# Layer norm of MLP tiles 8 to 11 moved from the attention's first block into the MLP's last group

## What was changed

The rows are cut otherwise: after the MLP the second half is two quarters instead of one half. The chain of tiles 8 to 11 is issued within MLP group 3, up to the moments of `x_res`; its last root and the whole chain of tiles 12 to 15 are in attention's first block. All later parts only have their numbers raised by one.

```diff
+FIRST, SECOND = slice(0, NT // 2), slice(NT // 2, NT)
+THIRD_QUARTER, LAST_QUARTER = slice(NT // 2, NT - TG), slice(NT - TG, NT)
+PARTS = [(None, FIRST), (None, SECOND), (0, FIRST), (0, SECOND)]
+PARTS += [(n, part) for n in (1, 2) for part in (FIRST, THIRD_QUARTER, LAST_QUARTER)]
+PARTS += [(3, FIRST), (3, SECOND)]
...
     def part(self, name, n):
...
+        return PARTS[n + 2 if name == "layer" else n][1]
...
# MLP, ScalarE
                 if g == 3:
                     p.x_stats_act(a, 4)
+                    p.layer_root(a, 3, None)
                 gelu(g, 0)
...
-                if g == 2:
-                    p.layer_scaled(a, 2)
+                if g >= 2:
+                    p.layer_scaled(a, g)
                 gelu(g, 1)
...
# MLP, GpSimd, behind the loop over groups
+            p.layer_added(g, 3)
...
# MLP, VectorE
                 if g == 3:
                     p.x_stats(v, 4)
+                    p.layer_stats(v, 3, None)
                 gelu_high(g)
...
-                if g == 2:
-                    p.row_stats(v, 2)
+                if g >= 2:
+                    p.row_stats(v, g)
+                if g == 3:
+                    p.x_variance(v, 5)
                 out(g)
...
# attention, first block, GpSimd
-                p.layer_added(g, 3)
+                p.layer_added(g, 4)
...
# attention, first block, ScalarE
+                p.x_stats_act(a, 5)
+                p.layer_root(a, 4, None)
                 xt_out(0)
-                p.layer_root(a, 3, None)
+                p.layer_scaled(a, 4)
                 xt_out(1)
-                p.layer_scaled(a, 3)
                 parts(0)
-                p.x_stats_act(a, 5)
                 xt_out(2)
+                p.x_stats_act(a, 6)
                 parts(1)
                 xt_out(3)
                 parts(2)
...
# attention, first block, VectorE
-                p.layer_variance(v, 3, None)
+                p.layer_variance(v, 4, None)
                 normed(0)
-                p.layer_factors(v, 3)
+                p.x_root_inverse(v, 5)
+                p.layer_factors(v, 4)
                 normed(1)
+                normed(2)
...
                 p.link(v, nc.vector.tensor_copy(rows(kl), none), "dve_step")
+                p.row_stats(v, 4)
+                p.x_stats(v, 6)
+                normed(3)
+                parts(0)
+                parts(1)
                 nc.vector.tensor_copy(rows(qm), none)
+                parts(2)
                 nc.vector.tensor_copy(rows(kl)[0:4], p.ones[DQ:DQ + 4, :].unsqueeze(1).to_broadcast([4, NT, P]))
-                p.row_stats(v, 3)
-                p.x_stats(v, 5)
-                normed(2)
-                parts(0)
-                normed(3)
-                for g in range(1, G):
-                    parts(g)
+                parts(3)
```

More of the change, by code:

```diff
@@ L209, in part @@
     def part(self, name, n):
[L211 to L217, removed]
+        return PARTS[n + 2 if name == "layer" else n][1]
     def added(self, n):
-        return NT * (n // 2 if n < 5 else 2 if n < 7 else 3)
+        return NT * PARTS[n + 2][0]
     def half(self, n):
@@ L1538, in _ @@
                         if g:
-                            half = p.part("layer", 3 + g)
+                            half = p.part("layer", 4 + g)
                             p.link(v, nc.vector.scalar_tensor_tensor(den[:, half], den[:, half], LN_EPS, den[:, half],
@@ L1543, in _ @@
                     if (g, kb) == (2, 0):
-                        p.layer_stats(v, 4, p.eps_rows)
+                        p.layer_stats(v, 5, p.eps_rows)
                     if (g, kb) == (2, TG * (g + 1) - 1):
-                        p.row_stats(v, 4)
-                        p.x_stats(v, 6)
-                        p.layer_stats(v, 5, p.eps_rows)
+                        p.row_stats(v, 5)
+                        p.x_stats(v, 7)
+                        p.layer_stats(v, 6, p.eps_rows)
                         for c in range(NT // 2):
                             p.normalise(p.x, p.x4[:, c, :], c).then_inc(p.sem("f_normed"), 1)
-                        p.row_stats(v, 5)
-                        p.x_variance(v, 7)
+                        p.row_stats(v, 6)
+                        p.x_variance(v, 8)
             @block.gpsimd
             def _(g):
-                p.layer_added(g, 4)
                 p.layer_added(g, 5)
+                p.layer_added(g, 6)
             @block.scalar
@@ L1568, in _ @@
                     if (g, kb) == (2, 2):
-                        p.layer_root(a, 4, p.eps_rows)
+                        p.layer_root(a, 5, p.eps_rows)
                     if g == 2 and 3 <= kb < 3 + NT // 4:
-                        p.layer_scaled(a, 4, slice(2 * (kb - 3), 2 * (kb - 3) + 2))
+                        p.layer_scaled(a, 5, slice(2 * (kb - 3), 2 * (kb - 3) + 2))
                     if (g, kb) == (3, 2):
-                        p.x_stats_act(a, 6)
-                        p.layer_root(a, 5, p.eps_rows)
+                        p.x_stats_act(a, 7)
+                        p.layer_root(a, 6, p.eps_rows)
                     if g == 3 and 4 <= kb < 4 + TG:
-                        p.layer_scaled(a, 5, slice(kb - 4, kb - 3))
-                p.x_stats_act(a, 7)
+                        p.layer_scaled(a, 6, slice(kb - 4, kb - 3))
+                p.x_stats_act(a, 8)
 def experts(p, out):
@@ L1674, in xt_out @@
                     nc.scalar.activation(p.xt[:, c % 2, :], pt[:, c % 2, 0:P], ACT.Copy).then_inc(S("f_xt_out"), 1)
-                p.layer_root(a, 6, p.eps_rows)
+                p.layer_root(a, 7, p.eps_rows)
                 xt_out(0)
                 xt_out(1)
-                p.layer_scaled(a, 6)
+                p.layer_scaled(a, 7)
                 for c in range(2, NT // 2):
                     xt_out(c)
-                p.x_stats_act(a, 8)
+                p.x_stats_act(a, 9)
                 for c in range(NT // 2, NT - TG):
@@ L1709, in normed @@
                     p.normalise(p.x, x4[:, c, :], c).then_inc(S("f_normed"), 1)
-                p.layer_variance(v, 6, p.eps_rows)
-                p.x_root_inverse(v, 7)
+                p.layer_variance(v, 7, p.eps_rows)
+                p.x_root_inverse(v, 8)
                 normed(NT // 2)
-                p.layer_factors(v, 6)
+                p.layer_factors(v, 7)
                 for c in range(NT // 2 + 1, NT - TG):
@@ L1721, in _ @@
                 step(nc.vector.tensor_scalar(spare[:], unfilled[:, 0:USED], -1.0, None, ALU.mult))
-                p.row_stats(v, 6)
-                p.x_stats(v, 8)
+                p.row_stats(v, 7)
+                p.x_stats(v, 9)
                 for c in range(NT - TG, NT):
@@ L1789, in _ @@
             def _(g):
-                p.layer_added(g, 6)
+                p.layer_added(g, 7)
         with ExitStack() as b:
@@ L1882, in _ @@
                 for n in range(2):
-                    p.layer_root(a, 7 + n, None)
-                    p.layer_scaled(a, 7 + n, slice(0, NT // 2 - n * len(OUT_BY_DVE)))
+                    p.layer_root(a, 8 + n, None)
+                    p.layer_scaled(a, 8 + n, slice(0, NT // 2 - n * len(OUT_BY_DVE)))
             @block.vector
@@ L1937, in _ @@
                     step(nc.vector.bn_stats(p.st[:, c, :], p.ao[:, c, :]))
-                    p.layer_stats(v, 7 + n, None)
-                v.wait_ge(S("layer_stats"), 9)
+                    p.layer_stats(v, 8 + n, None)
+                v.wait_ge(S("layer_stats"), 10)
                 for c in OUT_BY_DVE:
```

## The computation

```python
def mlp(x):       # weights 128 -> 512 -> 512 -> 512 -> 128
    h = silu(tlin(x, w1, s1)) * tlin(x, w2, s2)
    h = gelu(tlin(h, h1, s)); h = gelu(tlin(h, h2, s))
    return tlin(h, w3, s3)

def attention(X):
    Q, K, V = X @ Wq, X @ Wk, X @ Wv
    scores = where(causal, Q @ K.T, -inf)
    return softmax(scores / sqrt(64)) @ V

x = x + layernorm(mlp(layernorm(x)))
x = x + layernorm(attention(layernorm(x)))
```

## The kernel as it stood

| | us |
|---|---|
| median of three runs | 650.07 (649.62 to 651.41) |
| profiled execution, its own time | 649.43 |
| its span in the profile | 647.6 |
| PE busy, 396 to 404 and 404 to 412 us (MLP's last group) | 7.60 and 7.90 of 8 |
| PE busy, 420 to 428 us (handover) | 1.71 of 8, granted clock 0.73 |
| PE busy, 428 to 440 us | 8.86 of 12, granted clock 0.64 |
| DVE busy, 428 to 440 us | 10.27 of 12 |
| PE busy, 440 to 460 us | 18.82 of 20, granted clock 0.98 |

### One profiled run, no edit

How to read it: one execution, slowest core, us unless ns; L and a number is a source line. 1 busy time by engine, 2 the same in 40 slices (tenths; PEclk the granted TensorE clock), 3 DMA queues, 4 the chain that set the end, 5 groups by cost and what they waited for, 6 DMA issues and landing times. The chain is left out here.

```text
span 647.6 us, 8305 instructions
## 1 busy us (share of the span) xinstructions
PE 515.9 (80%) x2607; PEld 415.6 (64%) x2607; DVE 403.1 (62%) x966; ACT 238.3 (37%) x562; POOL 269.1 (42%) x273
## 2 busy tenths in 40 slices
PE   3966716999999999577899999949879887397840
PEld 2633315888888787455688888726769787297740
DVE  4539986989889998575444625076932525654537
ACT  2772600131221322236422443333046646044433
POOL 0005740778787777346233353131001101267743
PEclk9988857999999999868999999968969995589995
DMA  7000010000000000050000000060000002111222
GB/s 251 2 0 0 0 41 1 2 0 1 1 1 2 0 1 1 1 161 2 0 2 0 0 0 0 1 266 0 1 1 2 1 1 67 45 43 54 52 80 82
DMA packets 17431, 18.86 MB, mean 29 GB/s; under 512 B 4240, under 2 KB 14608, under 8 KB 17008
## 3 DMA queue, kind: packets, MB, share of 16 engines
q1 hardware_dynamic: 15920, 15.36, 7.2%
q0 software_dynamic: 1472, 3.02, 1.7%
HBM read 14.77 MB, written 3.60 MB: 28 GB/s over the span
## 5 line engine op out<-in xcount | busy, mean ns | idle before, releaser
L818 PE MATMUL terms_psum<-x_scaled,scores 128*128 128x256 f32 x512 | 115.7, 380 | 1.2 <-DVE terms L912 1.2
L818 PEld LDWEIGHTS terms_psum<-x_scaled,scores 128*128 128x128 f32 x512 | 95.2, 191 | 13.1 <-issue 1.4
L690 POOL TENSOR_TENSOR x_scaled<-x_heads,source_scale 128x512 f32<-128x512 f32 x62 | 66.9, 1110 | 9.0 <-PEq L138 9.0
L271 POOL TENSOR_TENSOR x_res<-x_res,layer_out 128x128 f32<-128x128 f32 x48 | 22.8, 505 | 107.0 <-ACT layer_out L264 106.9
L1068 PE MATMUL hidden_psum<-hidden_high,mlp_weights_high 128*128 128x512 f32 x128 | 51.8, 404 | 6.7 <-ACT gelu_out L1139 2.6
L1068 PE MATMUL hidden_psum<-hidden_low,mlp_weights_high 128*128 128x512 f32 x128 | 50.4, 394 | 0.0
L1068 PE MATMUL hidden_psum<-hidden_high,mlp_weights_low 128*128 128x512 f32 x128 | 50.4, 394 | 0.0
L885 DVE TENSOR_TENSOR terms<-terms_psum,target_scale 128x768 f32<-128x768 f32 (+1 forms) x32 | 34.7, 1085 | 18.8 <-PE terms_psum L823 18.8
L690 DVE TENSOR_TENSOR x_scaled<-x_heads,scale_psum 128x512 f32<-128x512 f32 x75 | 46.0, 680 | 0.0
L681 POOL TENSOR_TENSOR terms<-terms 128x768 f32<-128x768 f32 x15 | 27.2, 1815 | 45.2 <-DVE terms L885 45.2
L1877 ACT ACTIVATE expert_hidden<-slot_up_psum,slot_vecs 128x128 f32<-128x128 f32 x92 | 26.3, 368 | 45.3 <-PE slot_up_psum L1836 45.3
(11 more groups left out here) (297 smaller groups left out, 1202.3 us busy)
## 6 DMA issues: line engine op xcount, KB each, us to landing
expert_w<-in_ew1T SPq DMA_DIRECT2D x1, 2048.0 KB, 7.8
expert_w<-in_ew2T SPq DMA_DIRECT2D x1, 2048.0 KB, 12.2
x_res<-in_L_attn_x SPq DMA_DIRECT2D x4, 256.0 KB, 3.9
level_mask<-in_level_masks SPq DMA_DIRECT2D x1, 1024.0 KB, 10.3
mlp_late_weights<-in_h1T SPq DMA_DIRECT2D x1, 1024.0 KB, 5.2
mlp_late_weights<-in_h2T SPq DMA_DIRECT2D x1, 1024.0 KB, 8.9
rows<-payload SPq DMA_DIRECT2D x2, 512.0 KB, 3.2
layer_out<-routed SPq DMA_DIRECT2D x4, 256.0 KB, 3.7
```

The lines of the kernel that those rows point to most:

```text
L271: self.nc.gpsimd.tensor_tensor(self.x[:, c, :], self.x[:, c, :], self.ao[:, c, :], ALU.add).then_inc(self.sem("x_added"), 1)
L690: return engine.tensor_tensor(heads(xs[:, k, level, :]), heads(p.xb[:, c, :]), e, ALU.mult)
L818: nc.tensor.matmul(p_terms[:, l, :], gm[:, k, j, r, :], xs[:, k, j, r * DI:(r + 1) * DI], start=(n == 0), stop=(n == len(parts) - 1))
```

## Expected

Bounds: TensorE in the MLP's last group, then the VectorE, ScalarE and GpSimd chain in the handover. Group 2's 4.0 us gain (+1.0 already paid) less about 1.2 gives net about -2.8 us: 647.3 us, range 645.8 to 649.4.

## On the chip

New time over old: 0.9955, so close to no change.

| | before | after |
|---|---|---|
| median of 22 runs each, us | 649.61 | 646.05 |
| ratio | | 0.9955, 95% interval 0.9944 to 0.9967 |
| profiled execution, its own time, us | 649.43 | 646.58 |
| its span, us | 647.6 | 644.7 |
| first score matmul starts, us | 448.94 | 443.75 |

What follows compares the result with a forecast made beforehand.

Steps and rivals of the forecast that it cites:

- The main mechanism: Entering attention: tiles 8 to 11 are ready, so group 2 no longer waits for eight additions and row statistics (3.10 us).
- The cost in the MLP (+1.0 us): MLP group 3: ScalarE's second square root delays the first gelu, and with it TensorE's third block, by about 1.0 us.
- VectorE's saving of 0.3 us on entering attention: Entering attention, VectorE aggregates four tiles less (-0.3 us) and no longer idles 2.02 us; group 1 turned about 1 us sooner.
- Group 2's transposes: Attention's first block: TensorE, idle 3.14 us ahead of them, goes straight on; start near 433.1 instead of 437.15, 4.0 us sooner.
- First score: End of attention's first block: first score matmul at about 446.1 rather than 448.94, with about 1.2 us given back by copies.
- All later stages keep their order and move with it: Behind the first score matmul: every later stage shifts along with it in unchanged order; no further gain or loss was priced.
- The way to a slower kernel: MLP's 1.0 us passed on, low clock through projections, ScalarE's later root and VectorE's late copies: ends near 651, slower 0.05.

## Review

### Why the prediction of 647.3 us held, with two steps that missed and cancelled

The forecast was 2.8 us less, and 2.9 us less was measured (ratio 0.9955, 0.9944 to 0.9967; the medians 649.61 and 646.05 us are 3.6 apart). The main mechanism was right. That the number was met so closely is luck: the gain up to the first score was about 2 us larger than forecast, and 1.5 us that were not forecast were lost behind it.

**The main cause.** TensorE no longer waits 3.14 us ahead of group 2's transposes for the statistics of the last tiles, and its clock stays up for group 1. From the MLP's last copy out of PSUM to the last row maximum the profiles show 50.28 us before and 45.90 after. With the old order of attention's first block put back (four tiles in the chain, but group 2 normalised behind it) that stretch took 48.90 and 48.99 us in two profiles. So of the stretch's 4.4 us about 3.0 are from group 2 going ahead of the chain, and 1.3 from the chain having four tiles less. About half of what the order brings may be clock: with TensorE merely kept busy in that wait, by 24 unused transposes, the old kernel's stretch fell to 48.63 us. These shares hold for the stretch only. In whole executions the kernel with the old order was not slower than the changed one (0.9941 and 0.9969 of before, against 0.9955); the last paragraph of this part says where its profiles make that up.

**The cost in the MLP (+1.0 us) was right.** The forecast had ScalarE's second square root delay the first gelu, and with it TensorE's third block. TensorE's idle time ahead of the third block went from 0.40 to 1.39 us. With the two roots put back to back on ScalarE it was 0.66.

**VectorE's saving of 0.3 us on entering attention did not come.** The forecast took it from VectorE aggregating the moments of four tiles instead of eight. It does, but its first normalising starts 2.77 us behind the MLP's last copy, 2.69 before. It idled 0.88 us at the start of the block, 0.53 before, and the aggregate of four took 0.38 us rather than half of 0.64. The rest of that step held: group 1 is turned at 426.67 us, 1.2 sooner (1 forecast).

**Group 2's transposes: forecast 433.1 us instead of 437.15, measured 431.45.** The forecast took group 0's products at the speed they had before. But TensorE's waits ahead of them had become short (0.49 us instead of 2.43), and the granted clock rose from 0.50 to 1.00 just past 430 us, while they ran: k's products took 1.47 us instead of 1.92, v's 1.05 instead of 1.89. That the shorter waits brought the earlier rise is argued from these rows; no run changed the waits alone. In the kernel before, the clock rose at 434, just when TensorE ran out of work, and had fallen again by 438. Here 1.7 us more were gained than forecast: 0.3 is a lead that this execution had before the change acts, and most of the rest is this clock. The Trainium skill says in "TensorE: Matmul & The Clock Gate", Part 1, that the throttled state is the default and that activity releases it; the rise from 0.50 to 1.00 in the midst of group 0's products agrees.

**First score: forecast 2.8 us sooner, measured 5.2 sooner (448.94 to 443.75).** Group 2's transposes start 5.7 us sooner, the clock of group 1 adds 1.6 (3.2 us from group 2's transposes to group 3's, where the kernel before needed 4.8), and from group 3's transposes to the first score it took 9.12 us instead of 7.00, so that the end of the block gave back 2.1 us where 1.2 were forecast.

**"All later stages keep their order and move with it" is the step that failed.** The forecast had attention's first block end on VectorE because of its two late copies, gave them 1.2 us, and let the score stage take as long as before. It did not ask what TensorE does meanwhile. It idled 2.84 us, its clock fell to 0.50 as the scores began, and the way from the first score to the last maximum took 23.3 us instead of 21.8. With 24 unused transposes in that idle time, the first score was at the same place and the stretch was 44.48 us instead of 45.90: the low clock cost 1.4 us. With the two copies put back early, in place of a wait of 2.26 us that VectorE has there, it was 43.54: their late place cost 2.4 us in all, and that kernel took 643.44 us (0.9924 of before, 0.9897 to 0.9951, against 0.9944 to 0.9967 for the changed kernel; so it is the stretch, and not yet the whole time, that separates the two). So the gain that was sized too low and the loss that was not foreseen cancelled.

**The way to a slower kernel** that the forecast named (the 1.0 us in the MLP, a low clock through the projections, ScalarE's root and VectorE's copies coming late, together using up the gain) was half right. ScalarE's root did queue up (the 2.26 us wait), the late copies did take gain back, and a low clock did cost time, but at the scores. The clock did not stay low through the projections, and the three together used up less than half of the gain.

**Not settled.** Whole executions differ by more than the stretch explains. Each profile cut at the start of the MLP's last copy and at the last maximum (us):

| kernel | up to the copy | stretch | to the end of the span |
|---|---|---|---|
| before | 420.5 | 50.28 | 176.9 |
| before, TensorE kept busy ahead of group 2 | 419.6 | 48.63 | 175.3 |
| changed | 421.2 | 45.90 | 177.7 |
| changed, the two copies early | 419.5 | 43.54 | 176.3 |
| changed, TensorE kept busy ahead of the scores | 421.6 | 44.48 | 174.7 |
| changed, the two roots together | 420.9 | 46.20 | 173.0 |
| changed, old order in attention's first block | 419.4 | 48.90 | 177.2 |
| the same, second profile | 421.9 | 48.99 | 173.5 |

The stretch follows the edits. The last column does not: the code there is the same but for the numbers of its parts. The three kernels with 419.4 to 419.6 in the first column are those whose clock did not fall at the start of the MLP. Late in the softmax stage TensorE waits 2.1 us for ScalarE in all eight profiles. These are the work behind that wait and the window around it, in the changed kernel and in the second profile with the old order:

```profile
511.72 1.80 PE L1530 MATMUL v_sum<-v_rows,probs 128*128 128x129 f32 x8 [2.13 <-ACT probs L1576]
512.00:516.00 4.00, 4.00 (x20) 3.76 (x20) 0.85 (x4) 2.38 (x6) 1.37 (x3) 0.57 0.00 0
```

```profile
513.53 1.16 PE L1529 MATMUL v_sum<-v_rows,probs 128*128 128x129 f32 x8 [2.13 <-ACT probs L1575]
512.00:516.00 4.00, 2.47 (x19) 2.38 (x20) 2.55 (x10) 3.99 (x8) 0.92 (x2) 1.00 0.00 0
```

In six of the eight profiles the clock fell to 0.50 behind it; in the two with the shortest last column (173.0 and 173.5 us) it did not. Whether an edit moves these odds is open. It is not excluded: of 22 executions of the changed kernel none had a mean granted clock above 0.898, of 22 with the old order ten had 0.900 or more, and they are the ten fastest of those 22. So what each edit is worth in a whole execution is known less well than what it is worth in the stretch.

### What to carry to other kernels

When work is taken out of a wait, price three things: the wait itself, the level of TensorE's clock in the work behind it (here 1.65 and 1.4 us, each from one pair of profiles), and what the order now leaves at the end of the block. Work that depends on nothing belongs into a wait that the trace shows, not at the end, where all other engines wait for it. When ScalarE needs two roots of moments that VectorE makes, make both moments first: the second root then cost TensorE 0.26 us here instead of 0.99, as the exchange between the engines cost more than the operations.

### What the runs showed of the hardware

- Idle times of 1.18 us ahead of the scores left the granted clock at 1.00 (the kernel before, and the one with the copies early). It was at 0.50 a moment after idle times of 3.14, 2.84 and 2.24 us. The last was shorter than I had thought would matter.
- The length of the idle time alone did not decide. The same wait of 2.1 us in the softmax stage was followed by a clock of 0.50 in six profiles and of 1.00 in two.
- In the gaps of 2.2 to 3.1 us ahead of group 2 and of the scores the granted clock read 1.00 throughout and fell only within 0.5 us behind the start of the next work: 1.00 over 441.00 to 443.70 us with no matmul at all, then 0.50. Looking for the loss in the gap itself, one finds nothing there.
- Where the clock fell outside the change differed from execution to execution of nearly the same code (0.72 and 1.00 over 286 to 292 us). One profile of a kernel is one draw.
- A table load of ScalarE took 1.28 us. The Trainium skill gives 1283 ns for a change between two sets ("ScalarE activation tables: per-element evaluation and per-set limits", section "What a function is on this engine"); the trace agrees, and the second root, being the same function, needed no further load.
